# Which engine adds the columns of a strip, stage by stage

## The edit

The first half's columns were added by GpSimd and the second half's by VectorE throughout. Now VectorE adds both halves in the row stages (row0 to row3 and y) and in the tail, each engine adds one in the five short stages from features to norm2, and GpSimd adds both from scores to near. There are four strip buffers in place of two. On GpSimd the three fetches of a tile stand around the sums, and a sum is issued one half later than its strip.

```diff
+HELD = 4
...
-        strip = sb("strip", [128, HALVES, DENSE * C, XW])
+        strip = sb("strip", [128, HELD, DENSE * C, XW])
...
+        ON_POOL = {"features": (0,), "pool": (0,), "mix": (0,), "conv1": (0,), "norm2": (0,)}
+        for name in ("scores", "spell", "pick", "norm3", "rows", "near"):
+            ON_POOL[name] = (0, 1)
+
+        def added_by_pool(J):
+            if J >= LEFT:
+                return False
+            reached = (J + SHIFT) % (HALVES * GROUP_TILES) - SHIFT
+            name = [name for name, (lo, hi) in PLACE.items() if lo <= reached < hi][0]
+            return J % HALVES in ON_POOL.get(name, ())
...
+            def add_columns(J):
+                N, d = divmod(J, HALVES)
+                y = strip[:, J % HELD]
+                pool.wait_ge(strip_read, J + 1)
+                pool.tensor_tensor(y[:, :, 0:2], y[:, :, 0:2], y[:, :, 2:4], ALU.add).then_inc(summing, 1)
+                pool.wait_ge(summing, 2 * by_pool(J) - 1)
+                pool.tensor_tensor(y[:, :, 0], y[:, :, 0], y[:, :, 4], ALU.add).then_inc(summing, 1)
+                if N >= 2:
+                    pool.wait_ge(samp_turned, N - 1)
+                pool.wait_ge(summing, 2 * by_pool(J))
+                pool.tensor_tensor(samp[:, N % 2, PARTK * d:PARTK * (d + 1)], y[:, :, 0], y[:, :, 1], ALU.add
+                                   ).then_inc(summed, 1)
...
             def half(J):
                 N, d = divmod(J, HALVES)
-                if d == 0:
-                    y = strip[:, d]
...
-                    pool.tensor_tensor(samp[:, N % 2, 0:PARTK], y[:, :, 0], y[:, :, 1], ALU.add).then_inc(summed, 1)
-                    return
-                fetch(N + FETCHES)
+                if d == 1:
+                    fetch(N + FETCHES, 0)
+                if J > 0 and added_by_pool(J - 1):
+                    add_columns(J - 1)
+                if d == 1:
+                    fetch(N + FETCHES, 1)
+                    fetch(N + FETCHES, 2)
...
                 dve.wait_ge(strip_done, J + 1)
-                if d == 0 and N > 0:
-                    dve.wait_ge(summed, N)
-                if d == 1:
-                    dve.drain()
-                y = strip[:, d].rearrange("p (d c) x -> p d c x", d=DENSE)
+                if J >= HELD:
+                    if added_by_pool(J - HELD):
+                        dve.wait_ge(summed, by_pool(J - HELD))
+                    elif all(added_by_pool(j) for j in range(J - HELD + 1, J)):
+                        dve.drain()
+                y = strip[:, J % HELD].rearrange("p (d c) x -> p d c x", d=DENSE)
...
-                    return
-                if N >= 2:
-                    dve.wait_ge(samp_turned, N - 1)
-                dve.drain()
-                dve.tensor_reduce(samp[:, N % 2, PARTK * d:PARTK * (d + 1)], strip[:, d], AX.X, ALU.add
-                                  ).then_inc(samp_ready, 1)
+                if not added_by_pool(J):
+                    if N >= 2:
+                        dve.wait_ge(samp_turned, N - 1)
+                    dve.drain()
+                    dve.tensor_reduce(samp[:, N % 2, PARTK * d:PARTK * (d + 1)], strip[:, J % HELD], AX.X, ALU.add
+                                      ).then_inc(samp_ready, 1)
```

More of the change, by code:

```diff
@@ L303, in build, with by_pool, by_dve @@
         LEFT = HALVES * (ALL - GROUP_TILES) - SHIFT
+        ON_POOL = {"features": (0,), "pool": (0,), "mix": (0,), "conv1": (0,), "norm2": (0,)}
[7 more added lines that the diff above has]
+            return J % HALVES in ON_POOL.get(name, ())
+        POOL_SUMS = [0]
+        for J in range(HALVES * ALL):
+            POOL_SUMS.append(POOL_SUMS[-1] + added_by_pool(J))
+        def by_pool(J):
+            return POOL_SUMS[J + 1]
+        def by_dve(J):
+            return J + 1 - POOL_SUMS[J + 1]
         def beside_score(t, i):
@@ L564, in clear_edges, with fetch @@
                                        "p (i n) -> p i n", i=IMG)).then_inc(edges_out[h], 16)
-            def fetch(N):
+            def fetch(N, k):
                 if N >= ALL:
@@ L570, in fetch @@
                 t, i = divmod(n, IMG)
-                if n == 0:
+                if n == 0 and k == 0:
                     pool.wait_ge(corner_ready, b + 1)
@@ L577, in fetch @@
                         pool.wait_ge(edges_out[1], 16 * 4)
-                if N >= FETCHES:
+                if N >= FETCHES and k == 0:
                     pool.wait_ge(weighed, N - FETCHES + 1)
[L580 to L585, removed]
+                at = FETCHED * (TILES * i + t) + k
+                pool.indirect_dma_start(fetched[:, N % FETCHES, k].rearrange("p q c -> p (q c)"), None,
+                                        pairs_dram[b % 2],
+                                        bass.IndirectOffsetOnAxis(ap=corner[:, b % 2, at:at + 1], axis=0)
+                                        ).then_inc(fetched_in[N % FETCHES], 16)
             def windows(k):
@@ L613, in clip @@
                 pool.tensor_scalar(e, e, 1.0, 0.0, ALU.add, ALU.max).then_inc(near_ready, 1)
+            def add_columns(J):
[10 more added lines that the diff above has]
+                                   ).then_inc(summed, 1)
             def half(J):
                 N, d = divmod(J, HALVES)
-                if d == 0:
-                    y = strip[:, d]
[L619 to L622, removed]
-                    if N >= 2:
-                        pool.wait_ge(samp_turned, N - 1)
-                    pool.wait_ge(summing, 2 * N + 2)
-                    pool.tensor_tensor(samp[:, N % 2, 0:PARTK], y[:, :, 0], y[:, :, 1], ALU.add).then_inc(summed, 1)
-                    return
-                fetch(N + FETCHES)
+                if d == 1:
[5 more added lines that the diff above has]
+                    fetch(N + FETCHES, 2)
             windows(0)
@@ L663, in _ @@
                     for N in range(FETCHES):
-                        fetch(N)
+                        for n in range(FETCHED):
+                            fetch(N, n)
             for J in range(LEFT, HALVES * ALL):
@@ L938, in half @@
                                       w.broadcast_to([128, FETCHED, CORNERS, C]), ALU.mult).then_inc(weighed, 1)
-                    return
-                if N >= 2:
-                    dve.wait_ge(samp_turned, N - 1)
-                dve.drain()
-                dve.tensor_reduce(samp[:, N % 2, PARTK * d:PARTK * (d + 1)], strip[:, d], AX.X, ALU.add
-                                  ).then_inc(samp_ready, 1)
-                if n == 3 and b > 0:
+                if not added_by_pool(J):
[4 more added lines that the diff above has]
+                                      ).then_inc(samp_ready, 1)
+                if n == 3 and d == 1 and b > 0:
                     add_x(b - 1, 1)
-                if n == 19:
+                if n == 19 and d == 1:
                     add_x(b, 0)
@@ L1258, in turn_samples @@
             def turn_samples(N):
-                pe.wait_ge(samp_ready, N + 1)
-                pe.wait_ge(summed, N + 1)
+                if by_dve(HALVES * N + 1) > 0:
+                    pe.wait_ge(samp_ready, by_dve(HALVES * N + 1))
+                if by_pool(HALVES * N + 1) > 0:
+                    pe.wait_ge(summed, by_pool(HALVES * N + 1))
                 pe.wait_ge(weighed, N + 1)
```

## The computation

```python
x = x + _L0_conv_ref(_gn(x), ...)   # 5x5 patches, one expert of eight for each
x = x + _L1_conv_ref(_gn(x), ...)   # 3x3 convolution with weights mixed per image
x = x + _L2_conv_ref(_gn(x), ...)   # nearest of 512 codes for every pixel
x = x + _L3_conv_ref(_gn(x), ...)   # deformable 3x3 convolution
...
off = jnp.einsum('nchw,oc->nohw', inputs, w_grid) + b_grid[None, :, None, None]
...
sampled = jax.vmap(_bilinear_sample_one)(inputs, px, py)
out = jax.lax.conv_general_dilated(sampled, w_conv, window_strides=(k, k), padding='VALID', ...)
```

## Where the time went without the edit

| | before |
|---|---|
| median of 3 runs | 2272.35 us |
| the profiled execution, its own time | 2258.57 us |
| span in its profile | 2256.8 us |
| TensorE matmul busy | 1757.7 us (78%) |
| VectorE busy | 1453.8 us (64%) |
| GpSimd busy | 1236.4 us (55%) |
| ScalarE busy | 1198.1 us (53%) |
| VectorE's strip multiply: idle before it | 352.5 us, of which 162.5 us until GpSimd's sum |

### Its profile

One profiled execution on the slowest core, in us unless ns is written; L12 is line 12 of the kernel. 1 busy time (PEld: TensorE's weight loads), 2 busy tenths in 40 slices (PEclk: granted clock), 3 DMA queues, 4 the chain that ended last, 5 costly groups with the idle time before them and its releaser, 6 DMA issues.

```text
span 2256.8 us, 49063 instructions
## 1 busy us (share of the span) xinstructions
PE 1757.7 (78%) x18498; PEld 1423.8 (63%) x18498; DVE 1453.8 (64%) x3137; ACT 1198.1 (53%) x1803; POOL 1236.4 (55%) x1632
## 2 busy tenths in 40 slices
PE   0347377888788888889798888888888887988887
PEld 0213275678666775578566776667756786667776
DVE  3157357875687647875677646876478746885444
ACT  0013245656565546556565555655566565657665
POOL 2000255467654765457744656546654575557776
PEclk9985588999898998999999888989889998999999
DMA  6743475559555965559645964549555594224432
GB/s 185 153 127 99 124 181 152 148 151 208 145 142 145 211 156 139 147 153 209 163 131 143 200 147 130 158 125 229 138 147 149 146 210 131 74 81 135 116 114 63
DMA packets 286462, 333.17 MB, mean 148 GB/s; under 512 B 215336, under 2 KB 225576, under 8 KB 282004
## 3 DMA queue, kind: packets, MB, share of 16 engines
q1 hardware_dynamic: 250756, 236.26, 41.6%
q0 software_dynamic: 28048, 80.41, 14.3%
q10 hardware_dynamic: 7424, 13.37, 1.7%
HBM read 256.45 MB, written 60.09 MB: 140 GB/s over the span
## 4 chain that ended last, share of the span: by engine, by line
PE 30%; DVE 18%; issue 12%; POOL 10%; DVEq 8%; SPq 7%; DMA 7%; ACT 4%; another core or an unknown queue 2%; ACTq 1%; POOLq 0%
PE bank L1283 14%; POOL fetched L582 6%; PE bank L1382 4%; DVE code L1143 3%; DVEq L1142 3%; SPq L425 3%; PE bank L1340 3%; DVE strip L929 3%; DVE onehot L1150 2%; DMA arena<-picked_weights 2%; PE bank L1270 2%; PE bank L1401 2%; DVE top L1141 2%; SPq L407 2%
## 5 line engine op out<-in xcount | busy, mean ns | idle before, releaser
L1283 PE MATMUL bank<-picture,tent 128*128 128x160 f32 x6144 | 1013.3, 321 | 5.3 <-issue 5.2
L1283 PEld LDWEIGHTS bank<-picture,tent 128*128 128x128 f32 x6144 | 929.8, 205 | 111.8 <-issue 78.2
L582 POOL DMA_INDIRECT fetched<-row_pairs,corner x768 | 744.2, 969 | 236.5 <-issue 234.2
L929 DVE TENSOR_TENSOR strip<-bank,near 128x480 f32<-128x480 f32 x512 | 335.7, 656 | 352.5 <-POOL samp L626 162.5
L700 ACT ACTIVATE tent<-zs,row_at_sb 128x768 f32<-128x768 f32 x512 | 450.8, 929 | 30.9 <-PE bank L1283 17.6
L620 POOL TENSOR_TENSOR strip<-strip 128x192 f32<-128x192 f32 x256 | 171.4, 670 | 484.0 <-DVE strip L929 479.5
L704 ACT ACTIVATE tent<-tent 128x1536 f32<-128x1536 f32 x256 | 380.0, 1484 | 46.7 <-issue 24.0
L1382 PE MATMUL bank<-cb,xs 64*128 64x512 f32 x512 | 231.3, 708 | 28.3 <-DVE code L1143 15.8
L689 ACT COPY samp_t<-bank 96x384 f32<-96x384 f32 x256 | 119.5, 467 | 245.6 <-PE bank L1270 210.4
L1267 PE MATMUL bank<-ident_sb,samp 128*96 128x128 f32 x512 | 104.7, 287 | 138.8 <-issue 56.4
L1141 DVE MAX8 top<-bank 128x8 f32<-128x512 f32 x256 | 175.8, 687 | 43.7 <-PE bank L1382 30.7
(11 more groups left out here) (145 smaller groups left out, 1621.4 us busy)
## 6 DMA issues: line engine op xcount, KB each, us to landing
zs<-z_rows SPq DMA_DIRECT2D x256, 384.0 KB
picked_weights<-arena SPq DMA_DIRECT2D x15, 1800.0 KB
arena<-picked_weights SPq DMA_DIRECT2D x24, 720.0 KB
arena<-windows SPq DMA_DIRECT2D x288, 50.0 KB
arena<-xp SPq DMA_DIRECT2D x96, 136.0 KB
fetched<-row_pairs,corner POOLq DMA_INDIRECT x768
slice<-picked_weights SPq DMA_DIRECT2D x16, 720.0 KB
arena<-row_pairs SPq DMA_DIRECT2D x64, 160.0 KB, 5.8
```

What stands on the lines that cost most here:

```text
L582: pool.indirect_dma_start(fetched[:, N % FETCHES, k].rearrange("p q c -> p (q c)"), None, pairs_dram[b % 2], bass.IndirectOffsetOnAxis(ap= ...
L929: dve.tensor_tensor(y, STRIPS[J % 3][:, 0:DENSE * XW * C].rearrange("p (d c x) -> p d c x", d=DENSE, c=C), w.broadcast_to([128, DENSE, C, ...
L1283: m = pe.matmul(STRIPS[j % 3][:, XW * C * e:XW * C * (e + 1)], tent[:, N % TENTS, c, DENSE * d + e], picture[:, b % 2, i, c], start=(c == ...
```

## Measured

The kernel now needs 3.0% less time.

The kernel takes 2204.76 us (median of 10 runs, 2192.32 to 2218.1) against 2272.5 us for the kernel before in the same runs: a ratio of 0.970, 95% interval 0.9669 to 0.9731. It is faster by 3.0%. Ratios, here and in the experiments, come from the fast runs alone, so they are not always the quotient of the medians beside them.

A forecast was written before the change was run, and what follows sets the result against it. The prediction took GpSimd, then TensorE, to limit the tail, and VectorE and TensorE alternating to bound the scores. Gains of 31, 25 and 10 us made 66 us from 2272: about 2206 us, range 2165 to 2248.

The forecast's parts named there:

- sum of 66 us: Whole kernel: gains of 31 us in the tail, 25 in the scores and 10 in the row stages, from 2272 us.
- The tail, forecast at 31 us: Tail: taking the sum off GpSimd leaves TensorE as the limit, saving 0.8 us on each of 39 tiles.
- TensorE limits at 4.55 us per tile: Tail: TensorE, busy about 4.3 us of each 5.35, sets the pace at 4.55 us with its gaps.
- The scores, forecast at 25 us: Scores: ten reductions per group move from VectorE to GpSimd, counted as 3.5 us over each of seven groups.
- the two engines alternate in the chain: Scores: VectorE and TensorE alternate in the chain of waits, so 6.5 us off VectorE per group counts as 3.5.
- The row stages, forecast at a gain of 10 us: Row stages: VectorE takes twelve more reductions, GpSimd is relieved; counted as a gain of 1.5 us per group.
- The prediction's own way to end slower: Row stages: twelve additional reductions land on the chain, costing 56 us, while the scores give nothing; slower had chance 0.04.
- the 2297 us that were named: Whole kernel: time if the row stages cost 56 us, the scores give nothing and the tail gives 31 us.

## Review

### Why the time came out as forecast, and why the reasons were mostly wrong

The main cause of the gain is the new form of the sums (four strip buffers, GpSimd's fetches around a sum that it issues one half later), which the prediction put at nothing, and not the new division of labour, which it priced. With the form and the old division the kernel took 2197.01 us, a ratio of 0.9664 to the kernel before. With the new division in the old form it took 2280.97 us on a chip where the kernel before took 2243.38, a ratio of 1.0165. With both it takes 2204.76 us, 0.970. So the form by itself made the kernel faster by 3.4%, the division by itself slower by 1.65%, and on top of the form the division changes nothing that these intervals separate. In the change as it was made the order on GpSimd is what counts: with the new division and two buffers the new order took the ratio from 1.0165 to 0.9687, and two more buffers left it at 0.970.

The prediction was 2206 us, and 2204.76 us were measured. Its sum of 66 us is the 66.7 us between the two spans, but the terms are not, so the agreement is luck. (Stages are cut at the starts of VectorE's strip multiplies and summed over the seven groups that have a front beside them.)

- **The tail, forecast at 31 us, gave 6.4 us.** GpSimd did leave the chain, as forecast: VectorE's 104.7 us of waiting for its sum between 2010 and 2250 us are gone. The step that failed is "TensorE limits at 4.55 us per tile", taken from its busy time. Over the 38.5 tiles between the first and the last strip of the tail it measured 201.3 / 38.5 = 5.2 us, and VectorE waits for TensorE instead. Even the 6.4 us are uncertain: a kernel with the same tail, in which only the division from spell to near was put back, took 210.5 us there. TensorE's busy time was near the forecast, 171.16 / 38.5 = 4.4 us per tile, but didn't show when its results were there: ScalarE's copy began at 2068.35, freed by a semaphore, though the four-corner transposes that it copies are shown as ended at 2064.14. The Trainium skill, Perfetto Trace Analysis, section Tensor Engine Instruction (MATMUL, LD_WEIGHTS), says that the end of a matmul in a profile is an estimate; the 4.2 us here agree. What keeps TensorE's results back was not settled: the granted clock from 2060 to 2069 is recorded as 1.00, and ScalarE's making of the row weights (tent), with 16.6% of the tail's part of the chain that ended last beside 34.5% for TensorE's strips, is a rival that no run tested.
- **The scores, forecast at 25 us, gave 89.** Two steps failed. The form alone gave 39 of the 89 us (652.9 to 614.3), and the prediction didn't count it at all. And it halved VectorE's relief because "the two engines alternate in the chain"; the division gave the other 50 on top of the form, about the 46 us of its 70 reductions in full (70 x 653 ns). VectorE was the limit, busy for 79.39 of 94.31 us in one group's scores before and 72.45 of 79.78 after, and TensorE's granted clock in that stretch rose from 0.93 to 1.00. The stages beside the scores gave some of this back: with the division in the scores alone the kernel gained 36 us on the form (2197.01 to 2161.03).
- **The row stages, forecast at a gain of 10 us, lost 12.** The step that failed is that relieving GpSimd would pay for VectorE's twelve additional reductions. With the form and the old division the row stages take 489.8 us, a gain of 32; the new division of the whole change brings them to 534.2, 44 more. The prediction's own way to end slower, 8 us in each of seven groups, has the sign and nearly the size, but not the mechanism that it named, reductions on the chain: on the chain that ended last, followed back from the last instruction through the 534 us of row stages, VectorE has some 14 us, TensorE 313, ScalarE 87, and 40 have no name in the profile. With the form and the old division it is 3, 382, 4 and 3 of 490 us. What makes these stages longer stays open. Where only the row stages and the tail were given to VectorE, on top of GpSimd's both halves in the scores, the row stages took 98 us more and the kernel 72 (2161.03 to 2233.45 us). The total didn't rise to the 2297 us that were named because the form paid for it; without the form the ratio of 1.0165 would be about 2310 us from 2272.5, by this estimate.
- **The stages from spell to near were not in the sum, and lost 31 us.** GpSimd adds both halves there beside its fetches and its part of the column weights. With the first half alone on GpSimd they took 260.2 us instead of 280.5, but the row stages behind them then took 50 us more, so the price of this part can't be read from its own stage.

So the division of labour, read on top of the form, is -50 us in the scores, +44 in the row stages, +36 from spell to near, -12 from features to norm2 and -12 in the tail: +6 us, between two profiled executions of kernels whose medians differ by 8. With its part in the scores alone the kernel took 2161.03 us, the fastest of all that were run.

Why the form gains is shown as far as the waits go. The two engines waited for each other. GpSimd stood ahead of a sum until VectorE had written the strip (479.5 us), with the three fetches of the tile behind it in its stream; VectorE stood ahead of the next first strip until GpSimd had read the only buffer (162.5 us). The order alone (2219.36 us, ratio 0.9822) cuts the first wait to 1.7 us, the buffers alone (2236.01 us, 0.989) end the second, and both together give 3.4%. What is not settled is which part of the order does it, and why the order alone gains as much as it does while VectorE's wait for the sum grows to 202.3 us. The mean granted clock of the whole span, 0.903 before and 0.914 with the form and the old division, goes the same way, but after the whole change it is 0.895.

### What to carry to other kernels

In an engine's in-order stream it can matter more what a wait stands in front of than how much the engine does: before dividing the work anew, try to move the work that is ready ahead of the wait, and to give the other side a buffer more. When a change has two parts, run each alone; here one gained 3.4%, the other lost 1.65%, and the whole shows neither. And cut the span by stage with an instruction that comes a fixed number of times: a total that agrees with a forecast can hide terms of -89 and +31 us.

### What the runs showed of the hardware

GpSimd's first add of a strip, 128x192 elements, took 763 ns in the median before the change and 545 ns after it. What stood beside it makes the difference: before the change 144 of the 256 began while VectorE weighed fetched taps, and took 768 ns in the median, and the other 112 took 544. The delay goes the other way too. VectorE's weighing, which reads two SBUF operands, kept its median after the change (549 and 548 ns), but its mean went from 549 to 604 ns and its longest from 683 ns to 2.71 us. All 24 weighings of over 700 ns ran beside an add, a subtraction or a copy of GpSimd, and 201 of the 232 others beside none. The longest, with the five copies of GpSimd beside it:

```profile
817.79 2.71 DVE L968 TENSOR_TENSOR weighted<-fetched,share 128x384 f32<-128x384 f32 x1
817.80 3.17 POOL L616 COPY arena<-xp 128x500 f32<-128x500 f32 x5
```

VectorE's strip multiply, with one operand in PSUM, stayed (656 and 651 ns). The Trainium skill, GPSIMD Engine Reference, section Specifications, says that GpSimd shares its SBUF interfaces with VectorE and contends with VectorE instructions of two SBUF inputs; these numbers agree.

The same matmuls met different clocks: in one group's row stages the granted clock was 0.98 of the 2.4 GHz in a stretch of 73.08 us with TensorE busy for 90%, and 0.83 in a stretch of 99.23 us with TensorE busy for 84%, in a kernel that differs in the row stages by VectorE adding both halves.
